# Router set-up moved into the first period's chain, loads re-ordered, and the first period's share of the weight products moved to later periods

**Profile.** How to read it: one execution, slowest core, us unless ns; L and a number is a source line. 1 busy time by engine, 2 the same in 40 slices (tenths; PEclk the granted TensorE clock), 3 DMA queues, 4 the chain that set the end, 5 groups by cost and what they waited for, 6 DMA issues and landing times.

```text
span 250.8 us, 3341 instructions
## 1 busy us (share of the span) xinstructions
PE 202.5 (81%) x1042; PEld 157.5 (63%) x1042; DVE 154.6 (62%) x501; ACT 63.9 (25%) x169; POOL 125.2 (50%) x198
## 2 busy tenths in 40 slices
PE   2769999999998997898998995899955988995000
PEld 2548887686785776776876874768644836873000
DVE  0442032959989899799899899684740012987730
ACT  2010103133342152251332341322211002552310
POOL 1614022223387577476676665672673000388884
PEclk9968959999999999999999998999995999999555
DMA  6999999560002823003804811038186548002101
GB/s 188 373 384 416 425 413 394 185 285 0 0 1 86 292 88 126 3 0 118 341 5 128 332 43 64 0 84 352 49 286 211 175 122 340 4 23 84 58 27 57
DMA packets 11691, 41.12 MB, mean 164 GB/s; under 512 B 1726, under 2 KB 4818, under 8 KB 10265
## 3 DMA queue, kind: packets, MB, share of 16 engines
q1 hardware_dynamic: 9058, 35.45, 38.3%
q0 software_dynamic: 2096, 5.05, 5.3%
q10 hardware_dynamic: 520, 0.42, 0.6%
HBM read 29.64 MB, written 12.62 MB: 168 GB/s over the span
## 4 chain that ended last, share of the span: by engine, by line
PE 56%; DVE 16%; POOL 9%; issue 9%; DMA 6%; ACT 2%; POOLq 1%; SPq 0%; DVEq 0%
PE psW L861 16%; PE psTB L767 6%; PE psP L838 5%; POOL out_x L364 4%; PE psQ L811 4%; PE psKV L831 3%; DMA ring<-in_w12in 3%; PE psP L872 3%; PE psTA L792 3%; PE psTB L786 2%; DVE xres L516 2%; PE psTB L774 2%; DMA x_sb<-in_x_tok 2%; PE psV L819 2%; DVE disp L582 2%
## 5 line engine op out<-in xcount | busy, mean ns | idle before, releaser
L861 PE MATMUL psW<-ring 128*128 128x256 f32 x256 | 65.4, 404 | 5.4 <-DMA ring<-in_w12in 5.4
L861 PEld LDWEIGHTS psW<-ring 128*128 128x128 f32 x256 | 50.6, 203 | 15.8 <-DMA ring<-in_w12in 6.2
L767 PE MATMUL psTB<-arena,wc 128*128 128x256 f32 x64 | 15.7, 388 | 5.6 <-DVE xres L516 4.6
L300 POOL DMA_INDIRECT slot_rows<-disp,slot x16 | 16.3, 1016 | 6.5 <-issue 4.6
L364 POOL DMA_INDIRECT out_x<-disp,toki x16 | 16.5, 1032 | 4.2 <-issue 4.2
L257 POOL TENSOR_TENSOR disp<-xres,rows 128x512 f32<-128x512 f32 x8 | 10.2, 1270 | 14.7 <-DVE o_sb L555 13.4
L811 PE MATMUL psQ<-win_sb,hT 128*128 128x256 f32 x64 | 16.4, 401 | 0.7 <-ACT hT L376 0.7
L767 PEld LDWEIGHTS psTB<-arena,wc 128*128 128x128 f32 x64 | 11.6, 189 | 7.9 <-issue 5.3
L251 POOL TENSOR_TENSOR vareps_z<-mv_z,epst 128x2 f32<-128x2 f32 x8 | 3.5, 432 | 25.7 <-DVE mv_z L725 25.6
L263 POOL TENSOR_TENSOR hb<-h_sb,bo 128x512 f32<-128x512 f32 x8 | 10.1, 1266 | 12.2 <-DVE bo L657 11.6
L838 PE MATMUL psP<-wo_sb,oT 128*128 128x264 f32 x64 | 16.1, 395 | 0.0
(11 more groups left out here) (162 smaller groups left out, 434.6 us busy)
## 6 DMA issues: line engine op xcount, KB each, us to landing
ring<-in_w12in SPq DMA_DIRECT2D x8, 2048.0 KB, 8.1
slot_rows<-disp SPq DMA_DIRECT2D x8, 514.0 KB, 23.2
arena<-slot_rows SPq DMA_DIRECT2D x7, 514.0 KB, 6.1
out_x<-x_sb SPq DMA_DIRECT2D x8, 256.0 KB, 7.9
arena<-in_x_fm SPq DMA_DIRECT2D x1, 1536.0 KB, 20.6
x_sb<-in_x_tok SPq DMA_DIRECT2D x1, 1536.0 KB, 23.4
arena<-in_b1p SPq DMA_DIRECT2D x1, 1024.0 KB, 14.9
win_sb<-in_win SPq DMA_DIRECT2D x1, 768.0 KB, 11.9
```

The source lines that it names most:

```text
L300: pool.indirect_dma_start(out=xdisp, out_offset=bass.IndirectOffsetOnAxis(ap=slot[:, l, j:j + 1], axis=0), in_=disp[:, l * NJ + j, :], in_ ...
L767: last = pe.matmul(TB[:, h * L * P:(h + 1) * L * P], wc[:, c, h * P:(h + 1) * P], x_ft[:, j, c, :], start=(c == 0), stop=(c == 1))
L861: mm = pe.matmul(AC[:, c * D:(c + 1) * D], ring[:, e % 2, 0, t, c * P:(c + 1) * P], ring[:, e % 2, 1, t, :], start=(t == 0), stop=(t == 7))
```

**Timings so far.**

| what | value |
|---|---|
| time, median of 3 runs | 254.4 us (251.99 to 255.1) |
| the profiled execution's own time, and its span | 252.66 us, span 250.8 us |
| TensorE matmul busy | 202.5 us, 81% of the span |
| VectorE, GpSimd, ScalarE busy | 154.6, 125.2, 63.9 us |
| chain that ended last, by engine | PE 56%, DVE 16%, POOL 9%, issue 9%, DMA 6% |
| DMA rate in the first seven slices of 6.27 us | 188, 373, 384, 416, 425, 413, 394 GB/s |
| granted TensorE clock, mean | 0.916 |

**Task.**

```
x = x + xattn(layernorm(x), ctx, mask, W, diagonal)      # relu(x W^T) * diagonal against relu(ctx W^T), softmax over 77
h = layernorm(x)
y1 = ln1(h + mha(h))                                     # 4 heads, attention over the 2 rows of a pair
gates = softmax(y1 @ wg); idx = argmax(gates)            # 8 experts, 256 slots each, in token order
disp[slot] = y1                                          # slot = idx * 256 + position, dropped when full
ye = (disp @ w1[e] + b1[e]) @ w2[e] + b2[e]              # no nonlinearity between w1 and w2
y2 = ln2(y1 + keep * gate * ye[slot])
out = x + y2
```

**Modification.**

- Period 0 has no units of W1W2; periods 1 to 7 have 11 each (9 or 10 before), period 8 has 19 (16 before), period 9 keeps 32.
- `b12_sums` stands behind gap 1 instead of gap 0, with the VectorE addition's condition changed to match.
- The three router set-up steps stand earlier in period 0, and write to bank `PP[:, 1]` instead of `VB`. The bias and gain columns were repeated 128 times in the input `cols`; they are now single columns, broadcast in the matmul's operand, and `cols` is loaded by ScalarE's queue, with the diagonal in it.
- The SyncE queue issues the loads in another order, with waits between them. VectorE's `stats_x(0)` stands behind the weights' mean and x2n.

```
-UNITS = [(8, 8, 0), (2, 5, 2), (2, 5, 2), (2, 5, 2), (2, 3, 4), (2, 5, 2), (3, 5, 2), (2, 5, 2), (0, 12, 4), (9, 7, 16)]
+UNITS = [(0, 0, 0)] + [(2, 7, 2)] * 7 + [(2, 12, 5), (9, 7, 16)]
...
             sp.wait_ge(s_xf[0], 16)
+            sp.dma_start(wn_sb, wnat).then_inc(s_wn, 16)
+            sp.dma_start(win_sb[:, :, 0:3 * D], win).then_inc(s_win, 16)
             sp.dma_start(x_ft[:, 1], x_fm[:, 1]).then_inc(s_xf[1], 16)
             sp.dma_start(x_sb[:, 1], x_tok[:, 1]).then_inc(s_xt[1], 16)
-            sp.dma_start(ring[:, 0].rearrange("p w t d -> p (w t d)"), w12in[0]).then_inc(s_w[0], 16)
-            sp.dma_start(k_sb, cols).then_inc(s_k, 16)
-            sp.dma_start(win_sb[:, :, 0:3 * D], win).then_inc(s_win, 16)
-            sp.dma_start(wn_sb, wnat).then_inc(s_wn, 16)
             sp.dma_start(wo_sb[:, :, 0:D], wo).then_inc(s_wo, 16)
             sp.dma_start(rows[:, :, :].rearrange("p r d -> p (r d)"), rows_in.partition_broadcast(P)).then_inc(s_rows, 16)
+            sp.wait_ge(s_win, 16)
+            sp.dma_start(ring[:, 0].rearrange("p w t d -> p (w t d)"), w12in[0]).then_inc(s_w[0], 16)
             sp.dma_start(b1pad.rearrange("p t e m -> p (t e m)"), b1p).then_inc(s_b1, 16)
+            sp.wait_ge(s_zb, 1)
+            sp.dma_start(b12p[0:1, :, :].rearrange("p e d -> p (e d)"), b2).then_inc(s_b2, 16)
+            sp.wait_ge(s_rows, 16)
             sp.dma_start(ring[:, 1].rearrange("p w t d -> p (w t d)"), w12in[1]).then_inc(s_w[1], 16)
+            sp.wait_ge(s_w[0], 16)
             sp.dma_start(x_ft[:, 2:NJ], x_fm[:, 2:NJ]).then_inc(s_xf[2], 16)
             sp.dma_start(x_sb[:, 2:NJ], x_tok[:, 2:NJ]).then_inc(s_xt[2], 16)
-            sp.wait_ge(s_zb, 1)
-            sp.dma_start(b12p[0:1, :, :].rearrange("p e d -> p (e d)"), b2).then_inc(s_b2, 16)
             sp.wait_ge(s_zero, 1)
+            sp.wait_ge(s_w[1], 16)
             for e in range(E):
                 sp.dma_start(xdisp[e * CAP:(e + 1) * CAP].rearrange("(p r) d -> p (r d)", p=P), zero).then_inc(s_zd, 16)
...
                 for c in range(2):
-                    pe.matmul(PP[:, 0, 0:GC], k_sb[:, K_BV + c * P:K_BV + (c + 1) * P], wo_sb[:, c, :], start=(c == 0), stop=False)
+                    pe.matmul(PP[:, 0, 0:GC], k_sb[:, K_BV + c:K_BV + c + 1].broadcast_to([P, P]), wo_sb[:, c, :], start=(c == 0), stop=False)
...
                 if k == 0:
                     pe.wait_ge(s_cst, 16)
                     pe.wait_ge(s_ctxn, 16)
+                    router_setup()
                 if k < NJ:
                     probs_transposes(k)
...
                 if k < NJ:
                     attended(k)
-                finished = gap(k, 0)
+                if k == 0:
+                    wo_gate_setup()
+                gap(k, 0)
                 if k >= 2:
                     router_places(k - 2)
                 if k + 1 < NJ:
                     x1_rep(k + 1)
+                finished = gap(k, 1)
                 if done_b < finished:
...
                     b12_sums(done_b)
                     done_b += 1
-                gap(k, 1)
                 if k == 0:
-                    router_setup()
-                    wo_gate_setup()
                     bias_setup()
...
-                done = (sum(sum(u) for u in UNITS[:k]) + sum(UNITS[k][:1])) // 16
+                done = (sum(sum(u) for u in UNITS[:k]) + sum(UNITS[k][:2])) // 16
```

More of the change, by code:

```diff
@@ L26, with block_kernel @@
 C_ID, C_TOK, C_REV, C_SGN, C_PLACE, C_END = 0, 128, 144, 160, 176, 208
-K_G1, K_BQ, K_WG, K_BV, K_BO, K_BE1, K_END = 0, 2, 10, 26, 282, 538, 794
+K_G1, K_BQ, K_WG, K_BV, K_BO, K_BE1, K_DIAG, K_END = 0, 2, 10, 26, 28, 30, 32, 34
 R_BO, R_G1, R_BE1, R_G2, R_BE2 = range(5)
-UNITS = [(8, 8, 0), (2, 5, 2), (2, 5, 2), (2, 5, 2), (2, 3, 4), (2, 5, 2), (3, 5, 2), (2, 5, 2), (0, 12, 4), (9, 7, 16)]
-def block_kernel(nc, x_tok, x_fm, wx, ctx_fm, diagc, ctx_nat, mask, win, wnat, wo, cols, rows_in, b1p, w12in, b2, cst_in, out, xdisp):
+UNITS = [(0, 0, 0)] + [(2, 7, 2)] * 7 + [(2, 12, 5), (9, 7, 16)]
+def block_kernel(nc, x_tok, x_fm, wx, ctx_fm, ctx_nat, mask, win, wnat, wo, cols, rows_in, b1p, w12in, b2, cst_in, out, xdisp):
     with ExitStack() as ctx:
@@ L61, in block_kernel @@
         ctxT, ctx_sb = sb("ctxT", [P, 2, L * S2]), sb("ctx_sb", [S2, L, D])
-        diag_sb = sb("diag_sb", [P, 2])
         x2n = sb("x2n", [P, 2, L * S2])
@@ L124, in block_kernel @@
         xeT = ring[:, 0, 0, :, :].rearrange("p (b c) n -> p b c n", b=4)
-        s_wx, s_ctx, s_diag, s_ctxn, s_cst, s_k, s_wn, s_win, s_wo, s_rows, s_b1, s_b2, s_mask = [sem(n + "_loaded") for n in (
-            "wx", "ctx", "diag", "ctxn", "cst", "cols", "wnat", "win", "wo", "rows", "b1", "b2", "mask")]
+        s_wx, s_ctx, s_ctxn, s_cst, s_k, s_wn, s_win, s_wo, s_rows, s_b1, s_b2, s_mask = [sem(n + "_loaded") for n in (
+            "wx", "ctx", "ctxn", "cst", "cols", "wnat", "win", "wo", "rows", "b1", "b2", "mask")]
         s_xf = [sem(f"xf_loaded{i}") for i in range(3)]
@@ L370, in _ @@
             act.dma_start(ctxT[:, :, :], ctx_fm).then_inc(s_ctx, 16)
-            act.dma_start(diag_sb[:, :], diagc).then_inc(s_diag, 16)
+            act.dma_start(k_sb, cols).then_inc(s_k, 16)
             act.dma_start(cst[:, :], cst_in).then_inc(s_cst, 16)
@@ L622, in b12_add @@
                 dve.tensor_tensor(b12p[:, e, :], PP[:, 1, 0:D], b12p[:, e, :], ALU.add).then_inc(s_b12, 1)
-            stats_x(0)
             dve.wait_ge(s_wm, 1)
             dve.tensor_tensor(wc[:, :, :], wx_sb[:, :, :], QB[:, 0:D].unsqueeze(1).broadcast_to([P, 2, D]), ALU.subtract).then_inc(s_wc, 1)
-            dve.wait_ge(s_diag, 16)
+            dve.wait_ge(s_k, 16)
             dve.wait_ge(s_x2p, 1)
             for c in range(2):
-                last = dve.tensor_scalar(x2n[:, c, :], KV[:, c * L * S2:(c + 1) * L * S2], 0.0, diag_sb[:, c:c + 1], ALU.max, ALU.mult)
+                last = dve.tensor_scalar(x2n[:, c, :], KV[:, c * L * S2:(c + 1) * L * S2], 0.0, k_sb[:, K_DIAG + c:K_DIAG + c + 1], ALU.max, ALU.mult)
             last.then_inc(s_x2n, 1)
+            stats_x(0)
             dve.wait_ge(s_mask, 16)
@@ L634, in _, with setup_gate, setup_out_gate @@
             dve.wait_ge(s_nm, 1)
[L636 to L644, removed]
+            dve.wait_ge(s_k, 16)
+            for c in range(2):
+                last = dve.tensor_scalar(g1wg[:, c, :], k_sb[:, K_WG + c * E:K_WG + (c + 1) * E], k_sb[:, K_G1 + c:K_G1 + c + 1], None, ALU.mult)
+            last.then_inc(s_gw, 1)
+            dve.wait_ge(s_cst, 16)
+            dve.tensor_copy(placec[:, :], cst[:, C_PLACE:C_PLACE + 32]).then_inc(s_pc, 1)
+            def setup_gate():
                 dve.wait_ge(s_gw, 1)
                 dve.wait_ge(s_gm, 1)
-                dve.tensor_tensor(win_sb[:, :, 3 * D:3 * D + E], VB[:, 0:E].unsqueeze(1).broadcast_to([P, 2, E]), g1wg[:, :, :], ALU.subtract).then_inc(s_G, 1)
-                dve.tensor_copy(win_sb[:, :, 3 * D + E:WIN], VB[:, 16:24].rearrange("p (c h) -> p c h", c=2)).then_inc(s_kM, 1)
-                dve.tensor_scalar(nbwg[:, :], VB[:, 32:40], -1.0, None, ALU.mult).then_inc(s_bw, 1)
+                dve.tensor_tensor(win_sb[:, :, 3 * D:3 * D + E], PP[:, 1, 0:E].unsqueeze(1).broadcast_to([P, 2, E]), g1wg[:, :, :], ALU.subtract).then_inc(s_G, 1)
+                dve.tensor_copy(win_sb[:, :, 3 * D + E:WIN], PP[:, 1, 16:24].rearrange("p (c h) -> p c h", c=2)).then_inc(s_kM, 1)
+                dve.tensor_scalar(nbwg[:, :], PP[:, 1, 32:40], -1.0, None, ALU.mult).then_inc(s_bw, 1)
+            def setup_out_gate():
                 dve.wait_ge(s_wgp, 1)
-                dve.tensor_copy(wo_sb[:, :, D:GC], VB[:, 48:64].rearrange("p (c e) -> p c e", c=2)).then_inc(s_woG, 1)
+                dve.tensor_copy(wo_sb[:, :, D:GC], PP[:, 1, 48:64].rearrange("p (c e) -> p c e", c=2)).then_inc(s_woG, 1)
             def setup_bo2():
@@ L666, in _ @@
                     shift_max(k)
-                if k == 0:
-                    setup_early()
                 if k >= 2:
@@ L677, in _ @@
                     normed_y(k - 2)
+                if k == 0:
+                    setup_gate()
                 if k < NJ:
@@ L680, in _ @@
                 if k == 0:
-                    setup_late()
+                    setup_out_gate()
                 if 1 <= k <= NJ:
@@ L891, in router_setup @@
                 for c in range(2):
-                    pe.matmul(VB[:, 0:E], c256[:, :], g1wg[:, c, :], start=(c == 0), stop=(c == 1))
+                    pe.matmul(PP[:, 1, 0:E], c256[:, :], g1wg[:, c, :], start=(c == 0), stop=(c == 1))
                 pe.wait_ge(s_wn, 16)
@@ L895, in router_setup @@
                     for a in range(2):
-                        pe.matmul(VB[:, 16 + c * H:16 + (c + 1) * H], wn_sb[:, 0, a, c * P:(c + 1) * P], k_sb[:, K_BQ + a * H:K_BQ + (a + 1) * H], start=(a == 0), stop=(a == 1))
```

(18 more changed lines are left out.)

**Estimate beforehand.** TensorE was taken to set the pace from 18 us until the expert stage. From 254.4 us, 8 gained at the start, 3.5 lost in the middle and 7.8 at the end gave 257.7 us, range 251.5 to 261.5.

**After the run.** The kernel now needs 3.0% more time.

The changed kernel takes 260.76 us (median of 4 runs, 259.55 to 263.03) against 253.45 us for the kernel before in the same session: a ratio of 1.0297, 95% interval 1.0192 to 1.0402. It is slower, by 7.3 us in the medians and by 8.7 us in the spans of the two profiled executions (259.5 against 250.8 us); whether by more than 2%, the interval leaves open.

The account below looks back on a forecast made before the run.

Parts of the forecast that it names:

- The likeliest case: Whole kernel: time within 2% of the kernel before, chance 0.66; slower by over 2% had 0.25, faster by over 2% 0.09.
- The shorter first period gains 8 us: Start: period 1 could begin at about 23 us, tile 2's matmul at 37 instead of 44.82 us, about 8 us earlier.
- Thirteen more units cost 3.5 us in the middle: Before period 8: thirteen more units take 5.9 us, some sink into TensorE's holes, about 3.5 us lost.
- The later b12_sums and three more units cost 7.8 us at the end: Periods 8 and 9: waits of 4.2 and 3.3 us, units 1.3 us, less about 1 us for holes: 7.8 us.
- The strongest way to the other side: Whole kernel: loads land sooner, period 1 keeps 11 us, thirteen units vanish in holes; 251 us, no chance of its own.

**Why the prediction was right or wrong.**

Slower by a little was forecast, 257.7 us with 251.5 to 261.5 us, and 260.76 us was measured. The direction and the mechanism at the end were right. The likeliest case was put within 2%; the ratio came out at 1.0297 (interval 1.0192 to 1.0402), because the gain at the start was sized more than twice too large.

The main cause of the measured outcome is the new table of W1W2 units together with b12_sums behind the second gap. Put alone into the kernel before, they gave 263.33 us; the rest of the change without them gave 249.97 us (before: 253.96 us). Their cost lies mostly in the last two periods: b12_sums is the last reader of an expert's weights, so its late end delays the loads for experts 6 and 7. With b12_sums early there again, and one unit moved from the second gap to the first so that this is possible, the changed kernel fell from 260.76 to 252.25 us; with that unit moved alone it took 260.63 us. What should have paid for that cost, the shorter first period, was mostly lost to a load.

Step by step:

- **The shorter first period gains 8 us (mis-sized).** Its first half was right: without the units and with the set-up in the chain, period 1 was said to begin at about 23 us, and began at 23.68 (34.61 before). The prediction also named the next obstacle, the load of x_sb for tiles 2 to 7, and said that it could not land much before 35 us in either order; the matmul for tile 2 was to start 2 us behind it, at 37 us. The load landed at 37.43 us, 2.4 us later, and the matmul started at 39.59 us, 5.2 us ahead of before. And no price was set on TensorE's idle stretch of 7.57 us: the clock granted behind it was 0.50, and that matmul took 3.75 instead of 1.97 us. At its end the changed kernel was 3.45 us ahead (43.34 against 46.79), not 8. With tile 2's 512 KB put ahead of the weights in the queue, the matmul started at 31.44 us, took 1.97 us, and the kernel fell by 7.9 us to 252.85 us: the wait for that load was the cause of the lost gain.
- **Thirteen more units cost 3.5 us in the middle (size nearly right, one part missed).** From that matmul's end to period 8 the lead fell from 3.45 to 0.8 us, so 2.7 us. The holes took more than was said (the waits for VectorE fell from 8.7 to 4.3 us), but an unforeseen wait came in: experts now end inside a gap, and the next unit waits for ScalarE's copy out of the one bank of sums, 2.4 us in three places ahead of period 8. That the two misses point opposite ways, and so nearly cancel, is luck, and no run takes the middle by itself.
- **The later b12_sums and three more units cost 7.8 us at the end (mechanism right, the size in part by luck).** From the start of period 8 to expert 7's first unit it was 31.56 us and became 40.31, so 8.75 us. The forecast waits for weights were 4.2 us for expert 6, measured 3.14, and 3.3 us more for expert 7, measured 2.6: together 1.8 us short. A wait of 2.31 us for the copy in period 8, not forecast, made up for this.
- **Behind it, nothing was forecast.** From expert 7's first unit to the end of the span it took 60.7 us, 60.0 before. Expert 7's units took 10.00 us behind a wait of 7.96 us, against 9.33 us behind 5.37 us; that the longer wait made them slower is not shown, since with b12_sums early again they took 10.10 us behind 5.54 us.

Summed by the traces: -3.45 + 2.7 + 8.75 + 0.7 = 8.7 us, the difference of the spans; forecast was -8 + 3.5 + 7.8 = 3.3 us. Of the 5.4 us between them 4.55 are the first term. That the forecast time was off by only 3.1 us is luck: the medians differ by 7.3 us where the profiled executions differ by 8.7, and the forecast starts from 254.4 us where the kernel before came to 253.45. The strongest way to the other side, early loads that let period 1 keep 11 us while the units vanish in holes, was not what this order of loads gave. With tile 2 loaded early and b12_sums early in the last two periods the kernel took 242.93 us, against 253.97 us for the kernel before beside it.

**What to carry to other kernels.**

Work that is moved out of a latency-bound start also moves the start's next demand forward: read which load that next step needs, and when it lands, before counting the gain. A computation that is small itself but releases a double buffer (here 1 us of sums in front of a load that took 7.7 us from issue to landing) is to be placed by the load behind it, not by the hole that it fits in. And filler that shares one accumulator had better end at the edge of a gap, so that other work covers the copy: one unit moved for this cut a wait from 2.31 to 0.66 us, though by itself it brought no clear gain in time (260.63 against 260.76 us).

**What the runs showed of the hardware that was not expected.**

Loading tile 2 early gave back 7.9 us and early b12_sums in the last two periods 8.5 us; both together gave 17.8 us, a little more than the 16.4 us of their sum. The granted clock of the profiled execution rose along with it, to 0.935 from 0.914; the runs don't separate the clock's share.

The two longest waits of TensorE in the changed kernel's pipeline were followed by its lower clock. Behind the 7.57 us wait at the start it was 0.50. Behind the 7.96 us wait for expert 7 it was 0.50 up to 204 us, so that 32 matmuls took 10.00 us, where 22 of period 8 took 4.99 us. Behind shorter waits the clock went either way. After 2.31 us 22 matmuls took 4.99 us in the changed kernel; after 2.30 us they took 6.67 us with tile 2 loaded early, where the clock was 0.50 from 160 to 162 us. After 3.14 us 18 matmuls took 4.15 us; after 2.97 us they took 5.84 us in the run with one unit moved. So a wait's length alone did not tell which clock came behind it, and what decided it stays open.
